# An audio tower on one core: embedding and attention in shared turns

## The diff under test

The 23 turns now hold embedding too. In turns 0 to 15 each turn embeds half a group in four pieces (`unit`: one transposition of frames and two taps), laid between the products of attention. The first normalization of group g is in turn 2g+2, the projections of quad i in turn i+3, its scores in turn i+4, and the rest of its products in turn i+5. The second normalization and the routing go by a table (`second_norm`) of turn and position. To fit, attention has four PSUM banks in place of seven, frames have two after group 0 in place of four, several tiles have one buffer in place of two, and the embedding weights lie beside the expert inputs and in the second slot of expert weights, which is filled once embedding has ended. Loops over groups are unrolled.

```diff
-        PT_PS = [ps[:, 2 + j, :].rearrange("p (c n) -> p c n", c=4) for j in range(2)]
-        Q_PS = ps[:, 4, 0:QN]
-        K_PS = ps[:, 4, QN:2 * QN]
-        V_PS = ps[:, 5, :]
-        O_PS = ps[:, 6, 0:QN]
-        PR_PS = ps[:, 6, QN:2 * QN]
-        NORM_BANK = [7] * (GROUPS - 1) + [1]
+        PT_PS = [ps[:, j, :].rearrange("p (c n) -> p c n", c=4) for j in range(2)]
+        Q_PS = ps[:, 2, 0:QN]
+        K_PS = ps[:, 2, QN:2 * QN]
+        V_PS = ps[:, 3, :]
+        O_PS = ps[:, 3, 0:QN]
+        PR_PS = ps[:, 3, QN:2 * QN]
+        LN_BANK, TOKEN_BANK = 4, 5
+        def frame_bank(g, k):
+            return k % 4 if g == 0 else 6 + k % 2
...
+        EMBED_TURNS = 2 * GROUPS
+        TURNS = EMBED_TURNS + 7
+        def quad(t, lag):
+            return t - lag if 0 <= t - lag < QUADS else None
+        def embedded(t):
+            return (t // 2, t % 2 * 4) if t < EMBED_TURNS else None
+        def first_norm(t):
+            return t // 2 - 1 if t % 2 == 0 and 0 <= t // 2 - 1 < GROUPS else None
...
+            at, pos = {"centre": (8, 4), "square": (9, 0), "variance": (9, 0), "eps": (9, 0), "invert": (9, 0),
+                       "spread": (9, 2), "scaled": (9, 2), "x_hi": (9, 3), "x_lo": (9, 4), "logits": (9, 3),
+                       "q0": (9, 3), "exp": (9, 4), "q1": (10, 0), "q2": (10, 2), "gates": (10, 3), "q3": (11, 1), "cw": (11, 4)}[what]
+            return 2 * g + at, pos
...
+            def unit(t, k):
+                if embedded(t) is None:
+                    return
+                g, k0 = embedded(t)
+                if g + 1 < GROUPS:
+                    transpose_frames(g + 1, k0 + k)
+                for f in range(2 * (k0 + k), 2 * (k0 + k) + 2):
+                    embed(g, f)
...
             for t in range(TURNS):
...
+                for pos in range(5):
+                    if pos == 0:
...
+                        if quad(t, 4) is not None:
+                            scores(t - 4)
+                        if quad(t, 3) is not None:
+                            project_in(t - 3)
+                        if first_norm(t) is not None:
+                            first_centre(first_norm(t))
+                    if pos == 1 and first_norm(t) is not None:
+                        variance(first_norm(t), ln)
+                    if pos == 3 and first_norm(t) is not None:
+                        spread(first_norm(t), ln)
+                    for g in due(t, pos, "variance"):
+                        variance(g, l2)
+                    for g in due(t, pos, "spread"):
+                        spread(g, l2)
+                    for g in due(t, pos, "logits"):
+                        logits(g)
+                    for g in due(t, pos, "centre"):
+                        second_centre(g)
+                    if pos == 2 and quad(t, 5) is not None:
+                        flip(t - 5)
+                    if pos == 3 and quad(t, 5) is not None:
+                        weigh(t - 5)
+                    if pos == 4 and quad(t, 5) is not None:
+                        project_out(t - 5)
+                    if pos < 4:
+                        unit(t, pos)
```

More of the change, by code:

```diff
@@ L116, in audio_tower, with weight_taps @@
         xT_lo = parts_lo[:, 0:2 * XTN].rearrange("p (s r a m) -> p s r a m", s=2, r=STRIDE, a=GP)
[L117 to L122, removed]
+        def weight_taps(in_x, in_w, c):
+            flat = in_x[:, WT_AT + 4 * c * P:WT_AT + 4 * (c + 1) * P] if c < 3 else in_w[:, 1, 0:4 * P]
+            return flat.rearrange("p (f e) -> p f e", f=4)
+        free_at = GP * STRIDE * D
+        sq, diag, xg = (gflat[:, free_at + k * GN:free_at + (k + 1) * GN] for k in range(3))
+        assert free_at + 3 * GN <= 2 * TOK
+        at = [0]
         def carve(cols):
@@ L126, in carve @@
             return cflat[:, at[0] - cols:at[0]]
-        k_st = carve(2 * QN).rearrange("p (s a n) -> p s a n", s=2, a=4)
-        v_blk = carve(4 * 4 * D).rearrange("p (s a d) -> p s a d", s=4, a=4)
+        k_st = carve(QN).rearrange("p (a n) -> p a n", a=4)
+        k_blk = carve(4 * QN).rearrange("p (a h n) -> p a h n", a=4, h=4)
+        v_blk = carve(3 * 4 * D).rearrange("p (s a d) -> p s a d", s=3, a=4)
         probs = carve(2 * 16 * 64)
         prob = probs.rearrange("p (s r j h n) -> p s r j h n", s=2, r=2, j=2, h=4)
-        smax = carve(2 * 16).rearrange("p (s h) -> p s h", s=2)
+        pT = carve(8 * P).rearrange("p (j c n) -> p j c n", j=2, c=4)
+        o_st = carve(QN)
+        smax = carve(16)
         ssum = carve(2 * 16).rearrange("p (s h) -> p s h", s=2)
         assert at[0] <= 2 * TOK
[L135 to L139, removed]
-        S_PS = ps[:, 0:2, 0:2 * QN].rearrange("p r (j n) -> p r j n", j=8)
-        PT_PS = [ps[:, 2 + j, :].rearrange("p (c n) -> p c n", c=4) for j in range(2)]
-        Q_PS = ps[:, 4, 0:QN]
-        K_PS = ps[:, 4, QN:2 * QN]
-        V_PS = ps[:, 5, :]
-        O_PS = ps[:, 6, 0:QN]
-        PR_PS = ps[:, 6, QN:2 * QN]
-        NORM_BANK = [7] * (GROUPS - 1) + [1]
+        S_PS = ps[:, 0:2, 0:2 * QN].rearrange("p r (j n) -> p r j n", j=8)
+        PT_PS = [ps[:, j, :].rearrange("p (c n) -> p c n", c=4) for j in range(2)]
[7 more added lines that the diff above has]
+            return k % 4 if g == 0 else 6 + k % 2
         GW = RT * E
@@ L177, in audio_tower @@
         ln = {k: sem(f"s_ln_{k}") for k in ("xc", "sq", "var", "ve", "inv", "diag", "wide", "xn")}
+        l2 = {k: sem(f"s_l2_{k}") for k in ("xc", "sq", "var", "ve", "inv", "diag", "wide", "xn")}
         at_s = {k: sem(f"s_at_{k}") for k in ("pad", "wv", "qk", "kb", "q", "k", "s", "mx", "sub", "exp", "sum", "rec", "p", "t", "pt", "o",
@@ new lines, in embedded, with second_norm @@
+        def embedded(t):
+            return (t // 2, t % 2 * 4) if t < EMBED_TURNS else None
+        def first_norm(t):
+            return t // 2 - 1 if t % 2 == 0 and 0 <= t // 2 - 1 < GROUPS else None
+        def second_norm(g, what):
+            late = {"centre": (18, 0), "square": (18, 1), "variance": (18, 2), "eps": (18, 2), "invert": (18, 2),
+                    "spread": (18, 4), "scaled": (18, 4), "x_hi": (18, 4), "x_lo": (18, 4), "logits": (19, 0),
+                    "q0": (19, 2), "exp": (19, 2), "q1": (19, 3), "q2": (19, 4), "gates": (19, 4), "q3": (20, 1), "cw": (20, 1)}
+            if g == GROUPS - 3:
+                return late[what]
+            late = {"centre": (19, 2), "square": (19, 3), "variance": (19, 3), "eps": (19, 4), "invert": (19, 4),
+                    "spread": (20, 0), "scaled": (20, 0), "x_hi": (20, 1), "x_lo": (20, 1), "logits": (20, 1),
+                    "q0": (20, 2), "exp": (20, 3), "q1": (20, 4), "q2": (21, 1), "gates": (21, 1), "q3": (21, 2), "cw": (21, 2)}
+            if g == GROUPS - 2:
+                return late[what]
+            late = {"centre": (21, 0), "square": (21, 0), "variance": (21, 1), "eps": (21, 1), "invert": (21, 1),
+                    "spread": (21, 3), "scaled": (21, 3), "x_hi": (21, 3), "x_lo": (21, 3), "logits": (21, 4),
+                    "q0": (21, 4), "exp": (21, 4), "q1": (22, 0), "q2": (22, 1), "gates": (22, 1), "q3": (22, 2), "cw": (22, 2)}
+            if g == GROUPS - 1:
+                return late[what]
+            at, pos = {"centre": (8, 4), "square": (9, 0), "variance": (9, 0), "eps": (9, 0), "invert": (9, 0),
+                       "spread": (9, 2), "scaled": (9, 2), "x_hi": (9, 3), "x_lo": (9, 4), "logits": (9, 3),
+                       "q0": (9, 3), "exp": (9, 4), "q1": (10, 0), "q2": (10, 2), "gates": (10, 3), "q3": (11, 1), "cw": (11, 4)}[what]
+            return 2 * g + at, pos
@@ L217, in audio_tower, with due @@
+        def due(t, pos, what):
+            return [g for g in range(GROUPS) if second_norm(g, what) == (t, pos)]
+        COMBINED = {16: (0, 1), 17: (2,), 18: (3,), 20: (4,), 21: (5,)}
+        COMB_BANK = (6, 7, 5, 6, 5, 6, 5, 2)
         LAST_COMBINED = (0, 1)
@@ L346, in split @@
                                    ALU.subtract).then_inc(w_split, 1)
[L348 to L352, removed]
+            split(0, 0, 0)
             pool.tensor_tensor(quarter_mask[:, :], head_mask[:, 0:4], head_mask[:, 4:8], ALU.add).then_inc(s_const, 1)
@@ L395, in _ @@
             for t in range(TURNS):
[L396 to L408, removed]
+                for pos in range(5):
+                    for g in due(t, pos, "invert"):
+                        invert(g, 2, l2)
+                    if pos == 0 and quad(t, 3) is not None:
+                        mask(t - 3)
+                    if pos == 1 and first_norm(t) is not None:
+                        invert(first_norm(t), 0, ln)
+                    if pos == 2 and quad(t, 4) is not None:
+                        weights_of(t - 4)
+                    for g in due(t, pos, "x_lo"):
+                        low_part(g)
+                    for g in due(t, pos, "cw"):
+                        gate_weights(g)
+                if t == EMBED_TURNS:
```

(225 more changed lines are left out.)

167 lines of the change are left out of this document (45 added, 122 removed).

## The program it belongs to

```python
# tokens: 16-frame patches at stride 8, 46 per clip (N), 128 wide
h = einsum('bnpd,edp->bne', patches(x), W) + b
# attention inside each clip, 8 heads of 16
h = h + attn(layernorm(h))           # softmax(q k^T * 16**-0.5) v, then w_out, b_out
# 64 experts, hidden size 256; each token uses its best 42 by router probability
xt = layernorm(h)
top_w, top_idx = top_k(softmax(xt @ router_w + router_b), 42);  top_w = softmax(top_w)
comb = zeros(tokens, 64); comb[token, top_idx] = top_w
y = gelu(xt @ w1[e] + b1[e]) @ w2[e] + b2[e]      # for every expert e
out = h + sum_e comb[:, e] * y[e]
```

## Where the time went without the edit

| what | before |
|---|---|
| median of 3 runs | 1339.23 us (1337.95 to 1341.86) |
| profiled execution: its own time, its span | 1336.86 us, 1335.0 us |
| busy: TensorE, VectorE, ScalarE, GpSimd | 1274.1, 1100.1, 949.4, 331.6 us |
| chain that ended last | TensorE 89%, VectorE 4%, ScalarE 2% |
| mean granted TensorE clock | 0.973 of full speed |

### Its profile

One profiled execution on the slowest core, in us unless ns is written; L12 is line 12 of the kernel. 1 busy time (PEld: TensorE's weight loads), 2 busy tenths in 40 slices (PEclk: granted clock), 3 DMA queues, 4 the chain that ended last, 5 costly groups with the idle time before them and its releaser, 6 DMA issues.

```text
span 1335.0 us, 21897 instructions
## 1 busy us (share of the span) xinstructions
PE 1274.1 (95%) x6828; PEld 1050.2 (79%) x6828; DVE 1100.1 (82%) x1349; ACT 949.4 (71%) x1437; POOL 331.6 (25%) x297
## 2 busy tenths in 40 slices
PE   5998788769999999999999999999999999999998
PEld 5997566547888888888888888888888888888886
DVE  3332477657999999999999999999999999999997
ACT  3443355537878888787878788878787887888786
POOL 3111455421222222222222222222222222222220
PEclk7999899859999999999999999999999999999999
DMA  5440000032333333333233333332333233333321
GB/s 170 121 117 22 1 1 2 1 86 93 117 120 124 113 106 106 106 106 106 106 106 117 118 124 118 106 106 106 106 106 106 106 112 121 123 118 109 106 99 46
DMA packets 44848, 129.67 MB, mean 97 GB/s; under 512 B 4818, under 2 KB 32786, under 8 KB 36754
## 3 DMA queue, kind: packets, MB, share of 16 engines
q1 hardware_dynamic: 44818, 129.26, 29.2%
HBM read 126.98 MB, written 2.26 MB: 97 GB/s over the span
## 4 chain that ended last, share of the span: by engine, by line
PE 89%; DVE 4%; ACT 2%; POOL 1%; issue 1%; SPq 1%; DMA 0%; ACTq 0%; DVEq 0%; POOLq 0%
PE ps L644 13%; PE ps L634 13%; PE ps L646 13%; PE ps L635 13%; PE ps L633 13%; PE ps L645 13%; PE ps L445 2%; PE ps L435 2%; PE ps L446 1%; PE ps L447 1%; PE ps L469 1%; PE ps L512 1%; PE ps L462 1%; PE ps L528 1%; ACT cbuf L758 1%
## 5 line engine op out<-in xcount | busy, mean ns | idle before, releaser
L826 ACT ACTIVATE gbuf<-ps,b_col 128x512 f32<-128x512 f32 (+1 forms) x768 | 511.3, 666 | 200.6 <-PE ps L635 200.4
L1047 DVE TENSOR_TENSOR gbuf<-gbuf,cbuf 128x1024 f32<-128x1024 f32 (+1 forms) x384 | 511.6, 1332 | 73.1 <-ACT gbuf L826 62.5
L1054 DVE TENSOR_TENSOR parts_lo<-gbuf,parts_hi 128x1024 fp32r<-128x1024 f32 (+1 forms) x384 | 475.3, 1238 | 6.2 <-ACT parts_hi L835 6.2
L835 ACT ACTIVATE parts_hi<-gbuf 128x1024 fp32r<-128x1024 f32 (+1 forms) x384 | 390.1, 1016 | 4.0 <-DVE gbuf L1047 4.0
L644 PE MATMUL ps<-parts_lo,w_hi 128*128 128x512 f32 (+1 forms) x768 | 299.5, 390 | 0.7 <-DVE parts_lo L1054 0.7
L634 PE MATMUL ps<-x_hi,w_lo 128*128 128x512 f32 (+1 forms) x768 | 295.0, 384 | 0.0
L635 PE MATMUL ps<-x_hi,w_hi 128*128 128x512 f32 (+1 forms) x768 | 294.5, 383 | 0.0
L633 PE MATMUL ps<-x_lo,w_hi 128*128 128x512 f32 (+1 forms) x768 | 293.7, 382 | 0.2
L646 PE MATMUL ps<-parts_hi,w_hi 128*128 128x512 f32 (+1 forms) x768 | 293.6, 382 | 0.0
L645 PE MATMUL ps<-parts_hi,w_lo 128*128 128x512 f32 (+1 forms) x768 | 292.8, 381 | 0.0
L342 POOL TENSOR_TENSOR pool_tick<-eps_cols 128x1 f32<-128x1 f32 x62 | 11.9, 193 | 767.5 <-PE ps L646 767.5
(11 more groups left out here) (124 smaller groups left out, 842.2 us busy)
## 6 DMA issues: line engine op xcount, KB each, us to landing
cbuf<-comb_scratch SPq DMA_DIRECT2D x62, 1472.0 KB, 6.3
w_raw<-in_L_ffn_w SPq DMA_DIRECT2D x128, 128.0 KB, 5.9
gbuf<-in_x SPq DMA_DIRECT2D x32, 256.0 KB
gbuf<-in_x SPq DMA_DIRECT2D x32, 112.0 KB
cbuf<-comb_scratch SPq DMA_DIRECT2D x4, 512.0 KB, 4.6
out_y<-cbuf SPq DMA_DIRECT2D x5, 256.0 KB, 2.8
W_raw<-in_L_tok_W SPq DMA_DIRECT2D x1, 1024.0 KB, 4.9
cbuf<-comb_scratch SPq DMA_DIRECT2D x2, 448.0 KB, 4.2
```

The lines of the kernel that those rows point to most:

```text
L826: act.activation(gbuf[:, gs, s:s + m], ps[:, 6 + t % 2, 0:m], ACT.Gelu, bias=b1_col[:, b, :]).then_inc(gelu_done, 1)
L835: act.activation(g_hi[:, gs, s:s + n], gbuf[:, gs, s:s + n], ACT.Copy).then_inc(hi_done, 1)
L1047: dve.tensor_tensor(gbuf[:, gs, s:s + n], gbuf[:, gs, s:s + n], cbuf[:, cs, s:s + n], ALU.mult).then_inc(mul_done, 1)
L1054: dve.tensor_tensor(g_lo[:, gs, s:s + n], gbuf[:, gs, s:s + n], g_hi[:, gs, s:s + n].bitcast(F32), ALU.subtract).then_inc(lo_done, 1)
```

## Timing with the edit

The edit hardly moved the run time (-0.41%).

The changed kernel takes 1333.48 us (median of 8 runs, 1330.83 to 1336.62) against 1338.29 us before on the same chips: a ratio of 0.9959, 95% interval 0.9946 to 0.9971. It is faster by 5 us, where 22 us were forecast and 1302 to 1331 us was the range. The profiled execution took 1330.83 us, its span is 1329.1 us; VectorE is busy 1108.8 us against 1100.1, the others within 2 us of before.

The account below looks back on a forecast made before the run. Embedding was taken as bound by TensorE, attention partly by handovers between engines; 17 us saved by the end of turn 15 plus 5 us in the remainder made 22 us, so 1317 us, range 1302 to 1331.

Parts of the forecast that it names:

- Embedding stays 92 us of TensorE work and hides attention's handovers: Shared turns 0 to 15: embedding keeps its 92 us, attention's handovers pass behind it, TensorE stays dense; 17 us saved.
- 172 us for the shared turns: To the end of turn 15: 92 + 75 us of work plus some 5 us of waits, against 189 us before.
- the 5 us set aside for waits: Shared turns: some 5 us for waits left over between pieces of embedding and attention.
- the 167 us of work: TensorE work at full clock by the end of turn 15: 92 us embedding plus 75 us attention.
- What remains after the embedding takes 60 us, 5 less than before, as its turns are packed closer: Three quads and four groups' second normalization and routing, 65 us before: still handovers at a lowered clock, 5 us saved.
- The rival that the prediction named: Four in-order queues block each other: 2 us stall in each of 13 turns eats the gain; slower was given 0.09.

## Afterwards

### Why the prediction was wrong

The direction was right and the size wrong: 22 us were forecast, 5 us came (1338.29 to 1333.48 us). The changed kernel was 21.7 us ahead when the embedding ended, and 13 us of that were lost in the next three turns. In what follows a quad is four clips, turns 0 to 15 hold embedding and attention, and turns 16 to 18 are the first three without embedding; each turn is measured from one quad's scores to the next.

**Embedding stays 92 us of TensorE work and hides attention's handovers: right.** The prediction had 172 us for the shared turns, 17 us ahead of the old kernel. The changed kernel reached the scores of quad 12, the first after the embedding, 21.7 us earlier (201.0 against 222.7 us), with TensorE fully busy at the full granted clock from 60 to 140 us. In other executions with the same first 16 turns the lead was 18.5 to 24.4 us. TensorE stood idle for 4.6 us from 30 to 200 us, close to the 5 us set aside for waits, so the 167 us of work were put some 6 us too high. The Trainium skill, "Perfetto Trace Analysis", section Optimization Strategy, says that interleaving regimes may gain time where the most contended engine changes from one to the next. Here TensorE is the busiest engine in both (39.11 and 33.58 of 40 us in the kernel before), and interleaving gained those 21.7 us all the same.

**What remains after the embedding takes 60 us, 5 less than before, as its turns are packed closer: wrong, and the failed step.** From the scores of quad 12 to the last `x_lo` it took 79.4 us against 66.4 in the kernel before. Of the 13 us lost, all lie in turns 16 to 18: 40.2 us against 27.2. Another 2.5 us went between `x_lo` and the gate weights of the last group. The prediction counted the work left and took the number of turns for its length. It didn't ask what a turn costs when no embedding lies in it.

**The main cause, shown by runs for turns 17 and 18:** the new order sets normalization and routing of one group ahead of attention's products within a turn, on TensorE and on VectorE. With embedding between them this costs little. Without it the turn becomes a ring. In turn 17 it is scores, exponents, sums, a search of the routing, scaling, logits, weighing, output, next scores, 15.0 us in all. Of these, 1.8 us are a VectorE instruction that got little done beside GpSimd (last section). With the second normalization of groups 4 to 7 moved behind the last quad, turns 17 and 18 took 16.2 us and not 28.0. With attention's products put ahead of it after the embedding, and one search behind the scaling, the kernel took 1321.31 us (ratio 0.9881 to the kernel before, against 0.9959), and turn 17 took 9.1 us at the full granted clock. With the order left alone and idle products that held the same clock, turn 17 took 15.0 us, 2.3 us of them idle products on its chain. So at one clock the order is worth 3.6 to 5.9 us of turn 17, and the clock at most 2.3 us.

Turn 16 is a case of its own, 3.2 us of the 13. There the first normalization of the last group, whose embedding has just ended, stands ahead of the weighing. The turn took 12.2 us with the second normalization moved away too, and no run moved the first.

With the overlap alone undone and all else kept the kernel took 1388.81 us (one run). So the new order, with its fewer banks and single buffers, costs 51 us where nothing hides it, and the overlap earns some 56 us on top, net 5. Attention alone is dearer too: at the full clock a turn of it took 7.0 us in that run and 5.5 us before. No run tells fewer banks, single buffers and the order within attention apart there.

**The lowered clock: a smaller part, by an estimate.** In the tail, after turns in which TensorE waited again and again, the granted clock fell to 0.50, the lower of the two levels (1.2 GHz). Idle products that held it at 0.90 to 1.00 gave 1329.57 us; a lighter dose, under which it still fell to 0.53 in turn 17, gave 1325.88 us. Turns 16 to 18 stayed at 39.8 and 41.6 us, filler included, and the tail as a whole became 2 to 6 us shorter. On the chain of turns 16 to 18 TensorE's products take 25.7 us in the changed kernel; the same products took 18.4 us where the clock was held. That is 7 us, against some 3 us counted in the same way for the kernel before. By this estimate about 4 of the 13 us are the clock's. How much a held clock would give without the cost of its filler wasn't tried.

**The rival that the prediction named: right in kind.** It was that in-order queues block each other, with 2 us of stall in each of 13 turns. The blocking came, but not in the turns with embedding; it came in the three bare ones, which took 3 to 5.5 us longer each. No wait for a PSUM bank shows in those three: the only long wait of TensorE for one, 6.0 us for that of the normalization, came in turn 19, and from the scores of quad 15 to the last `x_lo` both kernels take 39 us.

### What to carry to other kernels

When two phases are interleaved, the order that suits the shared turns is also the order of the turns where only one phase is left; follow one such bare turn around its ring and price it before counting turns. After the phase that fills the waits has ended, put the products that close the loop ahead of side work that nobody in the loop needs. And to learn what an overlap earns, undo it alone: here it separated some 56 us of gain from 51 us of cost.

### What the runs showed of the hardware

A compare-and-multiply of 128x192 on VectorE (L1022, L1000 before), which took 357 to 359 ns in all eight executions in the kernel before, took 2.12 us in turn 17 of the changed kernel. The timeline of GpSimd there (start, duration, what):

```profile
218.70 1.41 POOL L394 TENSOR_TENSOR cbuf<-cbuf,quarter_mask 128x736 f32<-128x736 f32 x1
220.07 1.42 POOL L404 TENSOR_TENSOR cbuf<-cbuf 128x736 f32<-128x736 f32 x1
```

It started at 219.58 and ended at 221.7 us, 0.2 us after the second of these: it got little done while GpSimd worked. The Trainium skill, "SBUF — State Buffer", section Who interferes with whom, says that a VectorE instruction with two inputs from SBUF contends with a GpSimd instruction that reads SBUF; the trace agrees, with 1.8 us lost on the chain of turn 17. In the changed kernel six of its eight executions were longer than 0.36 us: two took 1.3 us, two 2.1 us and two 0.5 us. With the overlap undone and the order kept, four of eight took 2.12 us, so it is the new order that brings the two together, and not the overlap.
